# Three mixture-of-experts feed-forwards: from every expert over every token to slots sorted by expert

## The chip, the cores and the metric

The kernel is one program on one core of a Trainium2 chip. The core has a matmul engine (PE, TensorE), a vector engine (DVE), a scalar engine (ACT), a general engine (POOL, GpSimd) and a queue engine (SP) that issues most of the transfers; 16 DMA engines move data between HBM and the on-chip memory. The metric is device time in microseconds (us) of one execution, lower is better.

## The reference

A decoder of four layers works on `x` of 8 x 128 tokens (1024 tokens) and width 128, in float32. Each layer has an attention part, a cross part and a feed-forward. The feed-forwards of layers 1, 2 and 3 are mixtures of experts with the best two experts for each token:

```python
# layer 1: 16 experts, hidden 256, relu, biases
vals, idx = jax.lax.top_k(logits, 2)
w = jax.nn.softmax(vals - jnp.max(vals, axis=-1, keepdims=True), axis=-1)
cw = jnp.einsum('sbk,sbke->sbe', w, jax.nn.one_hot(idx, 16, dtype=x.dtype))
h = jax.nn.relu(jnp.einsum('sbd,edh->esbh', x, W1) + b1[:, None, None, :])
y = jnp.einsum('esbh,ehd->esbd', h, W2) + b2[:, None, None, :]
out = jnp.einsum('esbd,sbe->sbd', y, cw)
# layer 2: 8 experts, hidden 512, gelu, biases, residual inside; moe_out + y * dense_gates
# layer 3: 7 routed experts and 1 shared, hidden 512, gated:
_swiglu = lambda flat, g, u, d: (jax.nn.silu(flat @ g.T) * (flat @ u.T)) @ d.T
out = _swiglu(flat, shared_gate, shared_up, shared_down)
for e in range(7):
    routed = routed + combine[:, e:e + 1] * _swiglu(flat, routed_gate[e], routed_up[e], routed_down[e])
```

Layer 0's feed-forward (8 experts, hidden 64) has code of its own, `ffn0_stage`, which is not touched.

## The kernel before

The 1024 tokens lie in on-chip memory twice: `m.X` and the normalized `m.XN` with tokens on the partitions (128 tokens x 8 batches x 128), and `m.XNT`, the normalized one turned, with the width on the partitions. Twelve stages run one after another, each a block that all engines enter and leave together.

`expert_stage` (L1279) is called for layers 1, 2 and 3. `Route` multiplies `XNT` by the router's weights (L1260), and DVE finds each token's best two experts and builds `comb`, a table of a weight for each token and expert that is zero for the unchosen. Meanwhile PE already works, since the experts need only `XNT`: all experts are computed over all tokens, and `comb` is used only when a product is added to `X`.

The loop runs over pairs of experts (E/2 passes), and in a pass over four steps s: expert s//2 and half of the tokens s%2 (512 tokens). `up(s)` is FC matmuls with the expert's weights held and 512 tokens streamed (L1334; for the gated layer 3 also L1338), FC = 2, 4, 4 for layers 1, 2, 3. ACT applies the function to each result (L1377, or L1372, after which DVE multiplies at L1400). `to_down(s)` is 4 batches x FC matmuls of 128 x 128 x 128 (L1352). DVE adds each batch, weighted, to `X` (L1410). The order on PE is up 0, up 1, down 0, up 2, down 1, up 3, down 2, down 3, so PE has the next step's work while ACT and DVE finish the last one's.

SP fetches the weights of expert e (L1320) as soon as the one two experts back is done; the address comes from the loop counter. For layers 1 and 2 the experts' second bias is a small product of `comb`, turned, and `b2` (L1432 to L1457), added at the end. Then `Norm` computes the next `XN` and `XNT` (L305 to L331), except after layer 3, where SP stores `X` to `out`.

Of the kernel before, what the change touches and what calls it, by code (L numbers as in the profile page):

```python
# [17 lines left out]
U32 = mybir.dt.uint32  # L18
ACT = mybir.ActivationFunctionType
# [15 lines left out]
PAIRS, QUADS = 64, 16  # L35


class Steps:
# [82 lines left out]
class Model:  # L121


    def __init__(self, nc, ctx, dram):
# [23 lines left out]
        self.strict = lambda g, b: [(self.identb[:], bcast_mid(self.strictb[:], HG))]  # L148
        self.rel = sb("rel", [128, 2, D])
# [34 lines left out]
        self.sb, self.sem = sb, sem  # L184

# [501 lines left out]
class EarlyWork:  # L687
# [14 lines left out]
    def emit(self, block):  # L702
# [40 lines left out]
        def _(pool):  # L743
            pool.wait_ge(widened, 1)
# [433 lines left out]
class Route:  # L1178
# [6 lines left out]
    def __init__(self, nc, m, ctx, E, weight, kind, comb, rows=()):  # L1185
        self.nc, self.m, self.E, self.weight, self.kind, self.comb, self.rows = nc, m, E, weight, kind, comb, rows
        self.n = n = m.n_route
# [6 lines left out]
        self.ps = ctx.enter_context(nc.psum_tensor(f"logits{n}", [S, B, EP], F32))  # L1194

    def emit(self, block):
# [6 lines left out]
        def _(dve):  # L1203
# [28 lines left out]
            steps.done(dve, nc.vector.tensor_copy(indexf[:], index[:, :, 0:2]))  # L1232
            if kind in ("sigmoid", "softmax_all"):
# [12 lines left out]
            for k in range(2):  # L1246
# [4 lines left out]
            steps.done(dve, nc.vector.tensor_tensor(comb, comb, eq[:], ALU.add))  # L1251
            if kind == "softmax_all":

                steps.done(dve, nc.vector.memset(comb[:, :, E:E + 1], 1.0))
        self.comb_value = m.dve_steps.n

# [20 lines left out]
def expert_stage(nc, m, layer, routed, FC, kind, func, weights, rows=(), b2=None, gated=False, last=False,  # L1277
                 residual=None):
# [3 lines left out]

    E = 8 if gated else routed
    EP = 16 if E > 8 else 8
    E0, S0, U0, H0 = m.n_expert, 2 * m.n_expert, m.n_unit, m.n_hunit
    m.n_expert += E  # L1290
    m.n_unit += 2 * E * FC
    m.n_hunit += 2 * E * FC if gated else 0
# [3 lines left out]
    down = 2 * F if gated else F  # L1296
    with ExitStack() as ctx:  # L1297
        sb = lambda name, shape, dt=F32: ctx.enter_context(nc.sbuf_tensor(f"{name}_e{call}", shape, dt))
        comb = sb("comb", [S, B, EP])
        route = Route(nc, m, ctx, routed, m.w(f"{layer}_router"), kind, comb[:], rows)  # L1300
        W = [sb(f"W{i}", [128, down + F + (0 if gated else FC)]) for i in range(2)]
        hid = [sb(f"hid{i}", [128, FC, HALF]) for i in range(2)]
        silu = [sb(f"silu{i}", [128, HALF]) for i in range(2)]
        G = [ctx.enter_context(nc.psum_tensor(f"G{call}_{i}", [128, HALF], F32)) for i in range(2)]
        U = [ctx.enter_context(nc.psum_tensor(f"U{call}_{i}", [128, HALF], F32)) for i in range(2)] if gated else G
        Y = [ctx.enter_context(nc.psum_tensor(f"Y{call}_{i}", [S, B // 2, D], F32)) for i in range(2)]
# [3 lines left out]
        unit = lambda i, s, fc: i * (4 * FC) + (s * FC + fc)  # L1310

        order = [("up", 0), ("up", 1), ("down", 0), ("up", 2), ("down", 1), ("up", 3), ("down", 2), ("down", 3)]

        @block.sync
        def _(sp):
            with sp.Fori(0, E // 2) as i:  # L1316
                for e in range(2):

                    sp.wait_ge(m.y_done.sem, i * 4 + m.y_done.ended(S0 + 2 * e - 3))
                    sp.dma_start(W[e][:], weights[bass.ds(i * 2 + e, 1)].squeeze(0)).then_inc(m.w_loaded[e], 16)  # L1320

        @block.tensor
        def _(pe):
            with pe.Fori(0, E // 2) as i:
                def up(s):
                    e, half = s // 2, s % 2
                    if half == 0:
                        pe.wait_ge(m.w_loaded[e], i * 16 + 16 * (E0 // 2 + 1))
                    for fc in range(FC):
                        u = unit(i, s, fc)  # L1330
                        pe.wait_ge(m.act_done.sem, m.act_done.free(u + U0))
                        at = slice(fc * 128, (fc + 1) * 128)
                        cols = slice(half * HALF, (half + 1) * HALF)
                        t = nc.tensor.matmul(G[fc % 2][:], W[e][:, at], m.XNT[:, cols], start=True, stop=True)  # L1334
                        if gated:
                            pe.wait_ge(m.h_done.sem, m.h_done.free(u + H0))
                            at = slice(F + fc * 128, F + (fc + 1) * 128)
                            t = nc.tensor.matmul(U[fc % 2][:], W[e][:, at], m.XNT[:, cols], start=True, stop=True)  # L1338
                        t.then_inc(m.up_done.sem, 1)

                def to_down(s):
                    e = s // 2
                    last = unit(i, s, FC - 1)
                    if gated:
                        pe.wait_ge(m.h_done.sem, m.h_done.ended(last + H0))
                    else:
                        pe.wait_ge(m.act_done.sem, m.act_done.ended(last + U0))

                    pe.wait_ge(m.added.sem, m.added.free(i * 16 + (4 * (S0 + s) + 3)))
                    for b in range(B // 2):  # L1350
                        for fc in range(FC):
                            t = nc.tensor.matmul(Y[s % 2][:, b, :], hid[s % 2][:, fc, b * S:(b + 1) * S],  # L1352
                                                 W[e][:, down + fc * 128:down + (fc + 1) * 128],
                                                 start=(fc == 0), stop=(fc == FC - 1))
                    t.then_inc(m.y_done.sem, 1)

                for what, s in order:
                    (up if what == "up" else to_down)(s)

        @block.scalar  # L1360
        def _(act):
            with act.Fori(0, E // 2) as i:
                m.act_steps.enter(i, 1)
                m.load_table(act, func)
                m.act_steps.leave(E // 2)
                for s in range(4):
# [742 lines left out]
```

## Time and profile before

| | |
|---|---|
| time, median of 3 runs | 1525.89 us (1523.6 to 1533.68) |
| profiled execution, its own time | 1525.1 us |
| its span | 1523.3 us |
| PE busy | 1323.7 us (87%) |
| DVE busy | 885.7 us (58%) |
| ACT busy | 595.9 us (39%) |
| POOL busy | 447.9 us (29%) |
| granted clock of PE, mean | 0.873 of full speed |
| moved by DMA | 94.46 MB, mean 62 GB/s |

Busy time counts work only; a PE that is busy is not PE at its peak. A float32 matmul is recorded as two instructions, so x384 at L1334 are 192 matmuls, and the time of a matmul is twice the distance of two records. The granted clock is 1.00 at 2.4 GHz and 0.50 at 1.2 GHz. The three expert stages lie at about 679 to 808, 1016 to 1149 and 1343 to 1523 us of the span.

### The profile page before, as it was taken

What the parts mean: (1) busy time and instruction counts of PE and PEld (TensorE: products, weight loads), DVE (VectorE), ACT (ScalarE), POOL (GpSimd) and SP (SyncE); (2) the same over time, 40 slices, a digit from 0 to 9 for tenths busy, and PEclk for the clock granted to TensorE, in tenths of its full rate; (3) what the DMA queues carried; (4) which work ended last, traced back from release to release, by engine and by line L of the source; (5) the groups of instructions that cost most, each with busy time, mean ns of one, the idle gap of its engine ahead of it and who ended that gap; (6) DMA issues with size and microseconds to landing.
All of it is one profiled execution on the core that took longest, in us unless ns stands there. A gap on an engine that the chain in (4) does not pass through costs nothing. (4 is left out here: it accounts for less than half of the span.)

```text
span 1523.3 us, 31521 instructions
## 1 busy us (share of the span) xinstructions
PE 1323.7 (87%) x12561; PEld 905.6 (59%) x12569; DVE 885.7 (58%) x1642; ACT 595.9 (39%) x1343; POOL 447.9 (29%) x251
## 2 busy tenths in 40 slices
PE   3579889989879898979997967979998998689998
PEld 1268878888745554556773554546674545356665
DVE  7488888888656645663335844861125767453333
ACT  2434444444325434514332711744435654122221
POOL 5099989999454031010002101110001010000000
PEclk9657888887877899979997977989997979789999
DMA  2197677877510000001110000000100000011110
GB/s 96 44 239 215 204 205 208 211 210 207 193 28 2 2 0 1 2 14 31 39 28 1 2 1 1 1 29 28 41 14 1 2 1 1 1 42 42 41 41 14
DMA packets 47097, 94.46 MB, mean 62 GB/s; under 512 B 4848, under 2 KB 9216, under 8 KB 46720
## 3 DMA queue, kind: packets, MB, share of 16 engines
q1 hardware_dynamic: 46976, 92.76, 21.8%
q8 instruction: 87, 1.43, 0.4%
q14 instruction: 34, 0.28, 0.1%
HBM read 91.15 MB, written 1.59 MB: 61 GB/s over the span
## 5 line engine op out<-in xcount | busy, mean ns | idle before, releaser
L618 ACT ACTIVATE shifted_a<-scores,nmax_a 128x128 f32<-128x128 f32 x768 | 208.6, 387 | 87.9 <-DVE nmax_a L584 86.5
L1078 PE MATMUL decay<-delta,A_pairs 32*128 32x127 f32 x2048 | 176.3, 333 | 47.3 <-DVE small_pack L1172 19.5
L1153 ACT ACTIVATE decay<-decay 128x1016 f32<-128x1016 f32 x128 | 128.7, 1010 | 193.8 <-PE decay L1078 193.8
L1410 DVE SCALAR_TENSOR_TENSOR X<-Y,comb_e,X 128x128 f32<-128x128 f32 x256 | 72.1, 345 | 212.0 <-PE Y L1352 212.0
L1334 PE MATMUL G<-XNT,W_e 128*128 128x512 f32 x384 | 193.3, 614 | 1.6 <-DMA W_e<-L3f_w 1.1
L1078 PEld LDWEIGHTS decay<-delta,A_pairs 32*128 32x128 f32 x2048 | 153.7, 233 | 67.7 <-DVE small_pack L1172 24.7
L1352 PEld LDWEIGHTS Y<-W_e,hid_e 128*128 128x128 f32 x1536 | 179.1, 192 | 23.0 <-issue 19.1
L584 DVE TENSOR_REDUCE nmax_a<-scores 128x4 f32<-128x512 f32 x192 | 123.8, 686 | 110.4 <-PE scores L523 108.1
L325 POOL TENSOR_TENSOR rstd<-ve,neghalf 128x4 f32<-128x4 f32 x30 | 30.6, 1022 | 520.0 <-DVE ve L311 520.0
L1352 PE MATMUL Y<-W_e,hid_e 128*128 128x128 f32 x1536 | 179.2, 275 | 0.0
L1377 ACT ACTIVATE hid_e<-G,W_e 128x512 f32<-128x512 f32 x128 | 88.0, 687 | 127.4 <-PE G L1334 122.6
L590 DVE COPY PTs_a<-PT 128x512 f32<-128x512 f32 x192 | 123.6, 682 | 3.2 <-PE PT L531 3.1
L1334 PEld LDWEIGHTS G<-XNT,W_e 128*128 128x128 f32 x384 | 68.0, 194 | 83.3 <-issue 45.7
L531 PE MATMUL PT<-mamba_pack,shifted_a 128*128 128x128 f32 x768 | 113.0, 292 | 3.5 <-DVE PTs_a L590 2.7
L531 PEld LDWEIGHTS PT<-mamba_pack,shifted_a 128*128 128x128 f32 x768 | 87.8, 148 | 36.6 <-issue 20.8
L1064 POOL TENSOR_TENSOR pos_bias<-pos_bias,B 128x1024 f32<-128x1024 f32 x36 | 85.2, 2382 | 6.7 <-DMA pos_bias<-du_rows 6.4
L1372 ACT ACTIVATE silu_e<-G 128x512 f32<-128x512 f32 x64 | 38.2, 597 | 119.8 <-PE U L1338 119.8
L1400 DVE TENSOR_TENSOR hid_e<-silu_e,U 128x512 f32<-128x512 f32 x64 | 44.0, 688 | 66.4 <-ACT silu_e L1372 65.5
L523 PE MATMUL scores<-KH_a,QT_a 32*128 32x512 f32 x256 | 79.4, 698 | 0.6 <-POOL KH_a L507 0.5
L540 PEld LDWEIGHTS PO<-PTs_a,V 128*32 128x32 f32 x1536 | 36.9, 110 | 62.9 <-issue 33.2
L331 PE MATMUL norm_ps<-mamba_pack,XN 128*128 128x128 f32 x96 | 29.3, 425 | 46.9 <-DVE XN L315 46.4
L1338 PE MATMUL U<-XNT,W_e 128*128 128x512 f32 x128 | 66.7, 603 | 0.0
(329 smaller groups left out, 2016.9 us busy)
## 6 DMA issues: line engine op xcount, KB each, us to landing
pos_bias<-du_rows SPq DMA_DIRECT2D x72, 256.0 KB, 4.8
XN<-du_rows SPq DMA_DIRECT2D x38, 256.0 KB, 4.7
XNT<-du_rows SPq DMA_DIRECT2D x38, 256.0 KB, 4.8
O<-du_rows SPq DMA_DIRECT2D x36, 256.0 KB, 4.7
masked_cos<-du_rows SPq DMA_DIRECT2D x36, 256.0 KB, 4.7
masked_sin<-du_rows SPq DMA_DIRECT2D x36, 256.0 KB, 4.7
W_e<-L3f_w SPq DMA_DIRECT2D x8, 768.0 KB, 4.2
small_pack<-small SPq DMA_DIRECT2D x1, 4517.0 KB, 14.4
```

The lines of the kernel that those rows point to most:

```text
L523: nc.tensor.matmul(scores[u % 4][:], QT[rows, b * S:(b + 1) * S], KH[b % 2][rows, :, :], start=False, stop=True).then_inc(m.scored, 1)
L531: t = nc.tensor.transpose(PT[u % 2][:, j, :], shifted[u % 4][:, j, :], ident)
L584: nc.vector.tensor_reduce(nmax[:, u % 4, :], scores[u % 4][:], AX.X, ALU.min).then_inc(m.maxed, 1)
L590: nc.vector.tensor_copy(PTs[u % 4][:], PT[u % 2][:]).then_inc(m.pt_copied, 1)
L618: t = nc.scalar.activation(shifted[u % 4][:, j, :], scores[u % 4][:, j, :], ACT.Exp, scale=-1.0, bias=nmax[:, u % 4, j:j + 1])
L1064: nc.gpsimd.tensor_tensor(x, x, bcast_mid(B2[:, b * S:(b + 1) * S], PER), ALU.mult).then_inc(fed, 1)
L1078: t = nc.tensor.matmul(decay[k % DEEP][:, s, i, 1:S], A_pairs[strip, c, 4 * q + i, :, :].rearrange("p j n -> p (j n)"), delta[strip, c, b ...
L1153: nc.scalar.activation(x, x, ACT.Exp).then_inc(decayed, 1)
L1334: t = nc.tensor.matmul(G[fc % 2][:], W[e][:, at], m.XNT[:, cols], start=True, stop=True)
L1352: t = nc.tensor.matmul(Y[s % 2][:, b, :], hid[s % 2][:, fc, b * S:(b + 1) * S], W[e][:, down + fc * 128:down + (fc + 1) * 128], start=(fc ...
L1377: t = nc.scalar.activation(hid[s % 2][:, fc, :], G[fc % 2][:], func, bias=W[s // 2][:, down + F + fc:down + F + fc + 1])
L1410: nc.vector.scalar_tensor_tensor(out=x, in0=Y[s % 2][:, b, :], scalar=comb[:].rearrange("p b e -> p (b e)")[:, bass.ds(at, 1)], in1=x, op0 ...
```

## The change

`expert_stage` goes, and `sparse_stage` takes its place in all three layers; `ffn1_stage`, `block2` and `ffn3_stage` call it. Its steps:

1. **Places.** `Route` makes only one-hot rows of the two choices (`onehot`, 16 groups: 2 choices x 8 batches). Two bfloat16 matmuls count, for every expert, the tokens in earlier partitions and groups; ten DVE instructions in a chain turn this into `slot_i`, a row number for each token and choice, such that each expert's rows are contiguous and begin at a multiple of 128. Three more make `expert_i`, the expert of each block of 128 rows.
2. **Scatter.** POOL issues 16 indirect DMAs; each writes 128 rows of 512 bytes from `XN` (or `O` in layer 2) to rows of the HBM buffer `slots_x`.
3. **Loop over blocks.** The number of blocks is fixed at NB = E + (2048 - E)//128, the most that can be needed: 31, 23 and 22. SP reads the scattered rows back in groups of four blocks, PE turns them, DVE copies them (`XT`). For each block SP waits until block j - 3 is done, loads the block's expert number into a register and fetches that expert's weights into one of three buffers. PE does FC (gated: 2 FC) matmuls of 128 columns up and FC down.
4. **Return.** DVE copies four blocks' results, SP stores them to `slots_y`. After the last store POOL issues 16 indirect DMAs that gather each token's two rows into `back`, and DVE adds them, weighted, to `X`, two instructions for each batch.
5. **Dense parts.** The second bias of layers 1 and 2 is added to `X` ahead of the loop. In layer 3 the shared expert is computed over all 1024 tokens with 512 columns as before, between the router and the first block. `out` is stored in halves.

`slots_x` is zeroed once, by one DMA of 31 x 64 KB ahead of the relative-position table's, in the stage at about 420 us, where POOL also gets four memsets and one conversion.

```diff
-def expert_stage(nc, m, layer, routed, FC, kind, func, weights, rows=(), b2=None, gated=False, last=False,
-                 residual=None):
...
+def sparse_stage(nc, m, layer, routed, FC, kind, func, weights, source, rows=(), b2=None, gated=False, last=False,
+                 residual=None, affine=None):
...
+    NB = E + (2 * T - E) // 128
+    GROUPS = [range(q, min(q + 4, NB)) for q in range(0, NB, 4)]
...
+    DEEP, UPS, HIDS = 3, (2 if gated else 3), 3
...
         @block.sync
         def _(sp):
...
+            def fetch(j):
+                if j >= DEEP:
+                    sp.wait_ge(downed.sem, downed.at(j - DEEP + 1))
+                e = sp.value_load(expert_i[0:1, j:j + 1], min_val=0, max_val=E - 1)
+                sp.dma_start(W[j % DEEP][:], weights[bass.ds(e, 1)].squeeze(0)).then_inc(w_loaded[j % DEEP].sem, w_loaded[j % DEEP].by(16))
...
+            sp.wait_ge(listed.sem, listed.at(1))
+            for j in range(DEEP):
+                fetch(j)
+            sp.wait_ge(scattered.sem, scattered.at(16 * 16))
+            for q, js in enumerate(GROUPS):
+                rows = slots_x[js[0] * 128:(js[-1] + 1) * 128, :].rearrange("(j p) d -> p j d", p=128)
+                sp.dma_start(xs[:, js[0]:js[-1] + 1, :], rows).then_inc(slots_loaded[q].sem, slots_loaded[q].by(16))
+            stored = 0
+            for j in range(DEEP, NB):
+                fetch(j)
+                if j % 4 == 3 and j >= 7:
+                    store(stored)
+                    stored += 1
...
+        @block.gpsimd
+        def _(pool):
+            pool.wait_ge(m.slots_zeroed, 16)
+            pool.wait_ge(placed.sem, placed.at(1))
+            for b in range(B):
+                for k in range(2):
+                    g = k * B + b
+                    nc.gpsimd.indirect_dma_start(slots_x, bass.IndirectOffsetOnAxis(ap=slot_i[:, g:g + 1], axis=0),
+                                                 source[:, b, :], None).then_inc(scattered.sem, scattered.by(16))
+            pool.wait_ge(y_stored.sem, y_stored.at(16 * len(GROUPS)))
...
+            def up(j):
+                u = BESIDE + j
+                pe.wait_ge(w_loaded[j % DEEP].sem, w_loaded[j % DEEP].at(16 * (j // DEEP + 1)))
+                pe.wait_ge(turned_copied.sem, turned_copied.at(j // 4 + 1))
...
+                for fc in range(FC):
+                    at = slice(fc * 128, (fc + 1) * 128)
+                    t = nc.tensor.matmul(G[u % UPS][:, at], W[j % DEEP][:, at], x, start=True, stop=True)
...
+            turn(0)
+            for j in range(NB):
+                up(j)
+                if j % 4 == 1 and j // 4 + 1 < len(GROUPS):
+                    turn(j // 4 + 1)
+                if j >= 1:
+                    to_down(j - 1)
+            to_down(NB - 1)
...
+        def combine(dve, half):
+            for b in range(half * (B // 2), (half + 1) * (B // 2)):
+                x = m.X[:, b, :]
+                dve.wait_ge(gathered[b].sem, gathered[b].at(32))
+                weigh = lambda k: nc.vector.scalar_tensor_tensor(
+                    out=x, in0=back[:, k * B + b, :], scalar=route.wt[:, b, k:k + 1], in1=x, op0=ALU.mult, op1=ALU.add)
```

On SP, in layer 1's stage, the weights' issue before is a loop of two fetches whose address is arithmetic on registers (ISA); a row in brackets names what it waits for:

```order
L1316 UNCONDITIONAL_BRANCH
L1316 ISA
L1320 ISA [waits y_done]
L1320 DMA W_e<-L1f_w 128x514
L1319 REGISTER_ALU
L1320 ISA [waits y_done]
L1320 DMA W_e<-L1f_w 128x514
```

After, the same queue in the same stage, from the third fetch to the fifth:

```order
L1401 TENSOR_LOAD expert_i_s0
L1401 ISA x2
L1402 ISA
L1402 DMA W2_s0<-L1f_w 128x514
L1418 DMA xs_s0<-slots_x 128x4x128 [waits moe_scattered]
L1418 DMA xs_s0<-slots_x 128x4x128 x6
L1418 DMA xs_s0<-slots_x 128x3x128
L1401 TENSOR_LOAD expert_i_s0 [waits moe_downed]
L1401 ISA x2
L1402 ISA
L1402 DMA W0_s0<-L1f_w 128x514
L1401 TENSOR_LOAD expert_i_s0 [waits moe_downed]
```

The wait for the finished block now stands on a load of a number from on-chip memory into SP's register, and the fetch comes behind that load; there are 31 such fetches instead of 16.

On PE in the same stage, before, from step 0's up to step 1's down:

```order
L1334 MATMUL G_0<-XNT,W_e 128x512 [waits act_done]
L1331 REGISTER_ALU
L1334 MATMUL G_1<-XNT,W_e 128x512 [waits act_done]
L1349 REGISTER_ALU [waits act_done]
L1352 MATMUL Y_0<-W_e,hid_e 128x128 [waits added]
L1352 MATMUL Y_0<-W_e,hid_e 128x128 x7
```

After, blocks 3 and 4 of the loop and the downs between them:

```order
L1469 MATMUL G0_s0<-XT_s0,W0_s0 128x128 [waits moe_acted,moe_turned_copied,moe_w_loaded0_]
L1469 MATMUL G0_s0<-XT_s0,W0_s0 128x128
L1482 MATMUL Y0_s0<-W2_s0,hid2_s0 128x128 [waits moe_acted]
L1482 MATMUL Y0_s0<-W2_s0,hid2_s0 128x128
L1469 MATMUL G1_s0<-XT_s0,W1_s0 128x128 [waits moe_acted,moe_turned_copied,moe_w_loaded1_]
L1469 MATMUL G1_s0<-XT_s0,W1_s0 128x128
L1482 MATMUL Y0_s0<-W0_s0,hid0_s0 128x128 [waits moe_acted]
L1482 MATMUL Y0_s0<-W0_s0,hid0_s0 128x128
```

A fetched expert was used by 20 matmuls, 4 of them 512 columns wide; a fetched block is used by 4 matmuls of 128 columns, and every block's up waits for a fetch of its own.

On POOL, in the same stage, there was nothing between the norms; now the two lists stand there, ahead of the next norm's power:

```order
L1439 DMA slots_x<-XN,slot_i_s 3968x128 [waits moe_placed,slots_zeroed]
L1439 DMA slots_x<-XN,slot_i_s 3968x128 x15
L1445 DMA back_s<-slots_y,slot_i_s 128x128 [waits moe_y_stored]
L1445 DMA back_s<-slots_y,slot_i_s 128x128 x15
L349 UNCONDITIONAL_BRANCH
L354 TENSOR_TENSOR rstd<-ve,neghalf 128x4 [waits stats_ready] x2
```

The first list stands between the router and the first block, the second between the last block and the next norm.

## Rows read from the trace of the kernel before

**Rows 1.** Busy time by stretch: length, busy (instructions) by engine, PEclk, DMA share, GB/s.

```profile
682.00:798.00 116.00, 115.99 (x642) 81.56 (x643) 40.03 (x161) 44.99 (x73) 0.00 (x0) 0.99 0.12 33
1020.00:1139.00 119.00, 118.70 (x641) 80.01 (x642) 20.76 (x95) 50.14 (x73) 0.00 (x0) 0.99 0.09 29
1348.00:1519.00 171.00, 170.36 (x768) 107.02 (x768) 65.59 (x163) 44.31 (x73) 0.00 (x0) 0.98 0.09 31
```

**Rows 2.** Chain that ended last, in order of time: start, us, what.

```profile
1380.18 0.86 PE U L1338 x2
...
1386.19 7.14 PE Y L1352 x64
```

**Rows 3.** The timeline of layer 1's start: start, us, engine, line, what [idle before].

```profile
685.69 0.17 DVE L1232 CAST indexf_r<-index_r 128x16 f32<-128x16 uint32 x1
...
686.55 0.29 DVE L1248 TENSOR_TENSOR comb_e<-small_pack,indexf_r 128x128 f32<-128x128 f32 x1
```

**Rows 4.** The timeline where layers 2 and 3 have their two choices.

```profile
1022.11 0.17 DVE L1232 CAST indexf_r<-index_r 128x16 f32<-128x16 uint32 x1
...
1350.82 0.17 DVE L1232 CAST indexf_r<-index_r 128x16 f32<-128x16 uint32 x1
```

**Rows 5.** The timeline: second half's statistics after layers 1 and 2, last stores.

```profile
803.63 0.87 DVE L305 BATCH_NORM_STATS2 stats<-X 128x6 f32<-128x128 f32 x4
...
1144.35 0.87 DVE L305 BATCH_NORM_STATS2 stats<-X 128x6 f32<-128x128 f32 x4
...
1520.24 0.35 SPq L1939 DMA_DIRECT2D out<-X  x1
```

**Rows 6.** DMA issues: KB each, median us from issue to landing.

```profile
W_e<-L3f_w SPq DMA_DIRECT2D x8, 768.0 KB, 4.2
W_e<-L1f_w SPq DMA_DIRECT2D x16, 257.0 KB, 2.7
W_e<-L2f_w SPq DMA_DIRECT2D x8, 514.0 KB, 3.5
du_rows<-du SPq DMA_DIRECT2D x4, 256.0 KB, 2.6
...
rel_table<-tableT SPq DMA_DIRECT2D x1, 16.0 KB, 1.4
```

**Rows 7.** Line 1320 on SP: durations ns min/median/max.

```profile
L1320 SPq FUSED_REGOPS  x32: 46/46/52, 679.1 to 1476.9; - x32
L1320 SPq DMA_DIRECT2D W_e<-L1f_w x16: 332/333/371, 679.3 to 784.2; - x16
```

**Rows 8.** Groups of POOL, DVE and ACT by shape: busy us, mean ns.

```profile
L618 ACT ACTIVATE shifted_a<-scores,nmax_a 128x128 f32<-128x128 f32 x768 | 208.6, 387 | 87.9 <-DVE nmax_a L584 86.5
L325 POOL TENSOR_TENSOR rstd<-ve,neghalf 128x4 f32<-128x4 f32 x30 | 30.6, 1022 | 520.0 <-DVE ve L311 520.0
L1064 POOL TENSOR_TENSOR pos_bias<-pos_bias,B 128x1024 f32<-128x1024 f32 x36 | 85.2, 2382 | 6.7 <-DMA pos_bias<-du_rows 6.4
L720 DVE TENSOR_REDUCE table<-rel 128x32 f32<-128x256 f32 x1 | 0.4, 407 | 0.0
L1172 DVE TENSOR_TENSOR_SCAN h<-decay,pos_bias 128x1024 f32<-128x1024 f32 x18 | 40.8, 2278 | 6.1 <-ACT decay L1153 6.0
```

**Rows 9.** Busy time by stretch, in the scan stage and around layer 3's start.

```profile
161.00:166.00 5.00, 3.04 (x56) 2.60 (x57) 5.00 (x3) 2.42 (x5) 3.88 (x3) 1.00 0.68 199
166.00:170.00 4.00, 4.00 (x93) 3.60 (x88) 4.00 (x3) 1.10 (x2) 3.98 (x3) 0.57 0.86 235
182.00:187.00 5.00, 3.05 (x61) 2.70 (x64) 5.00 (x3) 3.42 (x6) 4.73 (x3) 1.00 0.63 200
187.00:198.00 11.00, 11.00 (x232) 9.91 (x228) 9.12 (x5) 2.56 (x4) 9.88 (x5) 0.53 0.92 229
1344.00:1353.00 9.00, 7.92 (x21) 5.25 (x22) 4.88 (x40) 2.33 (x4) 0.00 (x0) 0.50 0.48 177
```

**Rows 10.** The timeline of PE in the second of these stretches, its longest idle time.

```profile
185.16 1.16 PE L1078 MATMUL decay<-delta,A_pairs 32*128 32x127 f32 x16 [1.02 <-DVE h L1172]
```

More of the change, by code:

```diff
@@ L1245, in _ @@
                 steps.done(dve, nc.vector.tensor_tensor(wt[:, :, 1], wt[:, :, 0], tmp[:], ALU.mult))
-            for k in range(2):
+            for k in range(2 if self.onehot is None else 0):
                 out = comb if k == 0 else eq[:]
@@ L1296, in expert_stage @@
     down = 2 * F if gated else F
-    with ExitStack() as ctx:
[L1298 to L1306, printed above, removed]
-        norm = None if last else Norm(nc, m, ctx, m.X, m.XN)
-        block = ctx.enter_context(nc.Block())
+    WIDTH = down + F + (0 if gated else FC)
@@ L1322, in _ @@
         @block.tensor
         def _(pe):
[L1324 to L1328, printed above, removed]
-                    for fc in range(FC):
[L1330 to L1358, printed above, removed]
@@ new lines, in to_down @@
+            def to_down(j):
+                q = j // 4
+                pe.wait_ge(hidden.sem, hidden.at(BESIDE + j + 1))
+                if j % 4 == 0 and q >= 2:
+                    pe.wait_ge(y_copied.sem, y_copied.at(q - 1))
+                for fc in range(FC):
+                    t = nc.tensor.matmul(four(Y[q % 2])[:, j % 4, :], hid[j % HIDS][:, fc, :],
+                                         W[j % DEEP][:, down + fc * 128:down + (fc + 1) * 128],
+                                         start=(fc == 0), stop=(fc == FC - 1))
+                t.then_inc(downed.sem, downed.by(1))
@@ new lines, in shared_up, with shared_to_down @@
+            def shared_up(u):
+                half, fc = u // FC, u % FC
+                if u >= UPS:
+                    pe.wait_ge(hid_ready.sem, hid_ready.at(u - UPS + 1))
+                for ps, at in ((G, fc * 128), (U, F + fc * 128)):
+                    t = nc.tensor.matmul(ps[u % UPS][:], shared[:, at:at + 128], m.XNT[:, cols(half)], start=True,
+                                         stop=True)
+                t.then_inc(up_done.sem, up_done.by(1))
+            def shared_to_down(half):
+                pe.wait_ge(hid_ready.sem, hid_ready.at(FC * (half + 1)))
+                for b in range(B // 2):
+                    for fc in range(FC):
+                        t = nc.tensor.matmul(four(Y[half])[:, b, :], shared_hid[half][:, fc, b * S:(b + 1) * S],
+                                             shared[:, down + fc * 128:down + (fc + 1) * 128],
+                                             start=(fc == 0), stop=(fc == FC - 1))
+                t.then_inc(shared_down.sem, shared_down.by(1))
@@ L1431, in _ @@
+            if gated:
+                for u in range(UPS, 6):
+                    shared_up(u)
+                shared_to_down(0)
+                for u in range(6, 2 * FC):
+                    shared_up(u)
+                shared_to_down(1)
+                pe.wait_ge(begun.sem, begun.at(2))
+            else:
+                pe.wait_ge(comb_ready.sem, comb_ready.at(1))
                 for b in range(B):
@@ L1442, in _ @@
+                    t = nc.tensor.matmul(four(G[b // 4])[:, b % 4, :], combT[:, b * S:(b + 1) * S], b2, start=True,
+                                         stop=True)
                     if b % 4 == 3:
-                        t.then_inc(m.b2_done, 1)
-            @block.scalar
-            def _(act):
-                for half in range(2):
-                    act.wait_ge(m.comb_turned, k + half + 1)
-                    cols = slice(half * HALF, (half + 1) * HALF)
-                    nc.scalar.activation(combT[:, cols], norm.ps[0:EP, cols], ACT.Copy).then_inc(m.comb_copied, 1)
@@ L1452, in complete @@
[L1452 to L1460 removed]
+                        t.then_inc(b2_done.sem, b2_done.by(1))
@@ L1463, in ffn0_stage, with _ @@
+        if last:
+            @block.vector
+            def _(dve):
+                for half in range(2):
+                    combine(dve, half)
+        else:
+            norm.emit(block, combine)
 def ffn0_stage(nc, m):
```

344 lines of the change are left out of this document (246 added, 98 removed).

## The prediction

> **What bounds the kernel now.** I read the page's busy times first, then the busy time of the three expert stretches, because the change touches nothing else of weight. In [rows 1] PE is busy 115.99 of 116, 118.70 of 119 and 170.36 of 171 us at a clock of 0.98 to 0.99: these stages, 406 us together, are PE work at full rate, and DVE, ACT and the DMA engines (a share of 0.09 to 0.12) are cover. The chain of waits says the same of the last stage: nothing but PE from the first fetch to the last product. It also prices a matmul: one of 512 columns takes 0.86 us, and 32 of 128 columns take 7.14, that is 0.223 each [rows 2]. Cost goes by columns; a narrow matmul loses nothing.
>
> So less PE work would pay at once, and there is much less. A block is 4, 8 or 12 matmuls of 0.223 us: 0.89, 1.78 and 2.68 us, plus a turn of 0.22. That is 31 x 1.11 + 23 x 2.00 + 22 x 2.90 = 144 us, and 20.9 (16 x 0.86 + 32 x 0.223) for the shared expert: 165 us instead of 406. The question is what the loop waits for, and what has been put ahead of and behind it.
>
> **The fetch sets the block's period.** Before, one expert's fetch had 7 us or more of work beside it. Now block j's fetch starts when block j-3 is done. On PE the order is down(j-3), up(j-1), down(j-2), up(j), down(j-1). With L the time from "done" to "weights landed", and w one block's PE time, block j-1 is done L + w after block j-3, so the period is (L + w)/2 wherever that exceeds w. The landings are 2.7, 3.5 and 4.2 us [rows 6], from the issue on. Ahead of the issue come a semaphore and four small SP instructions (0.3 us, by 46 ns each in [rows 7]) and the new load of the expert's number into a register. No row shows such a load. It costs no less than a register operation, 0.05 us [rows 7], and hardly more than the shortest transfer there and back, 1.4 us [rows 6]; it is a round trip through memory, so I take 1.0, nearer the upper end. Then L = 4.0, 4.8 and 5.5 us.
>
> The DMA page of the Trainium skill (DMA: Bandwidth & Descriptors, Latency and other measured facts) gives a floor of about 0.6 us for such a load; by it the sum below would be an estimated 13 us lower (67 blocks x 0.4 / 2). No row here shows it.
>
> At full clock the periods are (4.0 + 1.11)/2 = 2.56, (4.8 + 2.00)/2 = 3.40 and (5.5 + 2.90)/2 = 4.20 us. At half clock PE's part doubles: 3.11, 4.40, and for layer 3 PE's own 5.80. ACT (0.39 us for each 128 x 128 piece [rows 8], 1.5 in a block of layer 2) and DVE stay below these and are cover.
>
> **Which clock.** PE is idle before the loop and starts at half rate: after the idle stretch ahead of layer 3 the clock is 0.50 although PE is busy 7.92 of 9 us [rows 9]. Then the loop keeps it busy 1.11 of 2.56 (43%), 59% and 69% of the time. The nearest rows are in the scan stage: twice, after 5 us in which PE was busy 3.04 and 3.05 us (61%), with no gap over about 1 us [rows 10], the clock went to 0.57 and 0.53 for the next 4 and 11 us, under a PE that was then busy throughout [rows 9]. So I put layer 1 mostly at half rate (3.0 us), layer 2 between (3.9) and layer 3 a quarter of the way (4.6). The first three blocks' weights wait already, so 28, 20 and 19 periods count: 84 + 78 + 87 = 249 us. All at full rate it would be 72 + 68 + 80 = 220, all at half 87 + 88 + 110 = 286.
>
> **The lists.** Each stage issues 16 scatters and 16 gathers from POOL, in a row, and the 16 scatters lie wholly ahead of the loop, the 16 gathers wholly behind: nothing else is left to do in layers 1 and 2. Let g be the time of one. It has no row. A whole SP issue takes 0.33 us [rows 7], a POOL pass over 128 x 1024 elements 2.38, and a small computed POOL instruction (a power of 128 x 4) 1.02 [rows 8]. POOL must work out 128 row addresses, so g is nearest to the last; with some dispatch I take 1.1, with 0.4 and 2.0 as ends. 96 x 1.1 = 106 us.
>
> **The fixed pieces.** Layer 1: `indexf` at 685.69 [rows 3]; two one-hots of 0.29 and the counting matmuls bring 687.1; the chain of ten is a scan (2.28 us for 1024, so 0.57), six of 256 elements at 0.41 [rows 8], three small at 0.17 and the waits between, 3.9 us: placed at 691.0. Then 16 g; 2.2 until the last scatter lands (between the small store's 1.4 and the 256 KB store's 2.6 [rows 6]); 2.7 to read the first slots, as for 257 KB; 2.0 for four turns and a copy; 10.3 until block 2 is done (two ups, a turn, a down at half clock 4.5, L, one block 1.8); 28 periods; 3.3 for the last copy and store; 16 g; 2.2; and 0.5 for two weighted adds. Apart from periods and lists that is 714.2, to be held against 803.63, where the second half's statistics start now [rows 5]: -89.4 us. Layer 2, with `indexf` at 1022.11 [rows 4], a chain of 2.9 and 15.5 until block 2 is done: 1054.7 against 1144.35 [rows 5], -89.7. Layer 3: `indexf` at 1350.82 [rows 4], placed at 1355.5. The shared expert's gates stand behind the placing on DVE, so its remaining 17.5 us of PE end near 1377, when the first slots arrive too (1355.5 + 17.6 + 2.2 + 2.7 = 1378): both hide each other. Then 1.3, 13.6 until block 2 is done, and at the end 3.3, 2.2, 0.5 and 3.1 from the last add to the end, as from 1520.24 now [rows 5]: 1384.4 against 1523.3, -138.9.
>
> **Edits at nothing.** The zeroing of `slots_x` (2 MB on SP's queue at 420 us) has until 430 before the table's store needs the queue; the table is used only in layer 1's attention. POOL's four memsets and conversion there stand beside a norm; about 1 us if that cover fails. `out` in halves is in the 3.1. The second bias, ahead of the loop now, lies under the scatter.
>
> **Sum.** -318.0 + 249 + 106 = +37 us. Against the profiled execution's 1525.1 (within 0.1% of the median 1525.89) that is **1562 us**, 2.4% slower: 240 us of PE work are gone, and transfers that nothing covers take their place.
>
> **Rivals.**
> *The lists are cheap.* The other side: if g is 0.4 the sum is -30, 1495 us. For: plain issues take 0.33. Against: those are issued by SP, not worked out on POOL. It decides at g = 0.71 (37/96 below 1.1); below 0.55 it is faster by over 1%.
> *The lists are dear.* g = 2.0 gives 37 + 86 = +123, 1648 us. For: POOL takes 2.38 on its large passes.
> *The clock stays up.* All periods at full rate: +8, 1533 us. For: the loops' gaps are about 1 to 1.5 us, and in the expert stages the clock once up stayed there. Against: the two falls in [rows 9], after gaps no longer.
> The Trainium skill's page TensorE: Matmul & The Clock Gate (HAM oscillation) ties the fall to an idle gap longer than these; this is the rival by that rule, and the falls in the scan stage speak against it.
> *Half clock throughout.* +74, 1599 us. For: layer 1's 43%. Against: layer 3's PE would be busy all the time at half rate, and in [rows 2] such a stretch runs at full rate.
> *The fetch's lead is longer.* A load of 2.0 us instead of 1.0 adds 67/2 = 33: 1595 us.
>
> **How the numbers follow.** The forecast's own range, with g from 0.9 to 1.3 at 0.2 x 96 = 19 us either way, is 1543 to 1581. Chances: the forecast 0.42, cheap lists 0.17, dear lists 0.12, clock up 0.13, half clock 0.10, long lead 0.06. The dear lists end above 1630, and the cheap ones under 1510, some of them above 1500. The range 1500 to 1630 leaves out about one in ten at each side. One per cent is about what a measurement can tell. Faster by over 1% (under 1511): 0.20, nearly all cheap lists. Within 1% (to 1541): 0.17, the clock that stays up and g near 0.8. Slower: 0.63.
>
> **What would show each step.** The 32 indirect DMAs on POOL between their first and last issue give g, 16 to a row with PE idle for about 22 us on either side in layers 1 and 2. The register load has a row on SP. The weights' landing will end PE's waits ahead of the ups, at periods near 3.0, 3.9 and 4.6 us, with granted clocks of some 0.6, 0.75 and 0.9. PE's busy time falls by about 200 us while the span does not. The forecast is wrong if g is below 0.7, if PE waits for something else than the fetch (SP held up by a store, ACT's order), or if the first list starts much later than 1 us after the places are there.

## The result and the profile after

The changed kernel took **1564.88 us** (median of 4 runs, 1561.79 to 1573.49) against 1526.11 of before beside it: a ratio of 1.0253, 95% interval 1.0224 to 1.0283. The forecast was 1562 and "slower". The profiled execution has a span of 1563.5 us, 40.2 over the 1523.3 of before.

PE's busy time fell by 173 us (to 1150.5), and the span grew. The busy time of the three block loops, first product to last, answers to [rows 1] (the same columns):

```profile
722.80:808.80 86.00, 58.23 (x275) 52.09 (x275) 9.55 (x14) 19.37 (x62) 0.00 (x0) 0.68 0.45 119
1088.20:1169.00 80.80, 54.85 (x387) 51.11 (x387) 7.38 (x11) 26.25 (x92) 0.00 (x0) 0.91 0.53 153
1430.90:1536.40 105.50, 79.60 (x546) 77.33 (x546) 20.89 (x33) 13.13 (x22) 0.00 (x0) 0.84 0.49 160
```

PE was busy 100% of its stretches; now it is busy 68, 68 and 75% of loops that take 272 us together, at granted clocks of 0.68, 0.91 and 0.84. What it waits for is in the timeline of PE in layer 3 (start, us, engine, line, what, idle before and its releaser):

```profile
1470.38 1.91 PE L1469 MATMUL G_s<-XT_s,W_s 128*128 128x128 f32 x8 [2.70 <-DMA W_s<-L3f_w]
1472.09 1.92 PE L1472 MATMUL U_s<-XT_s,W_s 128*128 128x128 f32 x8
1473.80 0.71 PE L1456 MATMUL turned_s<-mamba_pack,xs_s 128*128 128x128 f32 x4
1474.34 1.06 PE L1482 MATMUL Y_s<-W_s,hid_s 128*128 128x128 f32 x8
1475.23 1.06 PE L1469 MATMUL G_s<-XT_s,W_s 128*128 128x128 f32 x8
1476.13 1.06 PE L1472 MATMUL U_s<-XT_s,W_s 128*128 128x128 f32 x8
1477.02 1.06 PE L1482 MATMUL Y_s<-W_s,hid_s 128*128 128x128 f32 x8
1480.88 2.08 PE L1469 MATMUL G_s<-XT_s,W_s 128*128 128x128 f32 x8 [2.80 <-DMA W_s<-L3f_w]
```

Layer 3's blocks run in pairs: one wait for a fetch, then two blocks back to back, and the next wait ends about 10 us after the last. Here the first block's products run at half rate (1.91 us where the second's take 1.06). So it is after three of the loop's ten waits; after four the first group is slower in part (1.26 to 1.67 us), after three it is at full rate (1.16). The chain of waits shows the round trip that sets these 10 us: a block is done, SP loads the number, issues the fetch 0.7 us later, and the weights land (start, us, what):

```profile
1464.11 0.91 PE Y_s L1482 x8
...
1465.03 0.27 SPq L1401
...
1465.75 4.59 DMA W_s<-L3f_w
1470.38 1.91 PE G_s L1469 x8
1472.30 1.71 PE U_s L1472 x8
...
1476.14 4.70 DMA W_s<-L3f_w
```

Beside the loops stand the lists. Around layer 1's loop, the busy time ahead of and behind it, then POOL's first rows and its two groups:

```profile
696.40:722.80 26.40, 6.67 (x29) 5.15 (x29) 3.49 (x8) 1.17 (x2) 15.61 (x16) 0.50 0.36 112
808.80:833.80 25.00, 0.01 (x1) 0.00 (x0) 7.62 (x26) 0.00 (x0) 16.20 (x17) 0.50 0.18 50
```

```profile
697.97 0.96 POOL L1439 DMA_INDIRECT slots_x<-XN,slot_i_s  x1 [0.30 <-issue]
699.24 0.96 POOL L1439 DMA_INDIRECT slots_x<-XN,slot_i_s  x1 [0.30 <-issue]
...
715.63 0.96 POOL L1439 DMA_INDIRECT slots_x<-XN,slot_i_s  x1 [0.30 <-issue]
```

```profile
L1439 POOL DMA_INDIRECT slots_x<-XN,slot_i_s x32: 954/958/1247, 696.4 to 1424.1; - x32
L1445 POOL DMA_INDIRECT back_s<-slots_y,slot_i_s x48 | 45.4, 946 | 312.7 <-DMA slots_y<-xs_s 299.0
```

One list every 1.25 to 1.28 us, 0.95 busy and 0.30 of issue, 16 in a row. PE is busy 6.7 of the 26.4 us ahead of the loop and idle in the 25 us behind it. The rows by which the lead and the landings were sized: the register load on SP (ns min/median/max) and the issues (KB, median us to landing), to be held against [rows 6, 7]:

```profile
L1401 SPq TENSOR_LOAD <-expert_i_s x76: 262/268/1012, 697.0 to 1525.6; - x76
L1401 SPq FUSED_REGOPS  x76: 152/152/181, 697.5 to 1525.9; - x76
L1401 SPq SEQ_ASSERT  x76: 18/18/33, 697.8 to 1526.1; - x76
```

```profile
W_s<-L3f_w SPq DMA_DIRECT2D x22, 768.0 KB, 4.5
W_s<-L2f_w SPq DMA_DIRECT2D x23, 514.0 KB, 3.9
W_s<-L1f_w SPq DMA_DIRECT2D x31, 257.0 KB, 2.8
...
back_s<-slots_y,slot_i_s POOLq DMA_INDIRECT x48, 2.5
```

Where the time stands, from `indexf` to the second half's statistics (layers 1, 2) or to the end (layer 3), as in [rows 3 to 5]. Of after, from the timeline of DVE:

```profile
689.16 0.17 DVE L1270 CAST indexf_r<-index_r 128x16 f32<-128x16 uint32 x1
...
833.81 0.87 DVE L334 BATCH_NORM_STATS2 stats<-X 128x6 f32<-128x128 f32 x4
...
1056.45 0.17 DVE L1270 CAST indexf_r<-index_r 128x16 f32<-128x16 uint32 x1
...
1193.97 0.87 DVE L334 BATCH_NORM_STATS2 stats<-X 128x6 f32<-128x128 f32 x4
...
1398.77 0.17 DVE L1270 CAST indexf_r<-index_r 128x16 f32<-128x16 uint32 x1
```

| stage | before | after | change | forecast |
|---|---|---|---|---|
| layer 1 | 117.9 | 144.7 | +26.7 | +29.8 |
| layer 2 | 122.2 | 137.5 | +15.3 | +23.5 |
| layer 3 | 172.5 | 164.7 | -7.8 | -16.3 |
| outside the three | | | +6.0 | 0 |

### The profile page after: what moved, and what is told of

Its sections match the earlier page's. It is cut to its first block and busy times, and to the rows that moved or that the text cites. A ratio compares the mean times of both kernels' runs of the same rounds, so it can differ in the third digit from the quotient of the medians.

```text
span 1563.5 us, 29276 instructions
## 1 busy us (share of the span) xinstructions
PE 1150.5 (74%) x11843; PEld 842.7 (54%) x11843; DVE 847.0 (54%) x1477; ACT 523.2 (33%) x1316; POOL 540.7 (35%) x352
## 5 line engine op out<-in xcount | busy, mean ns | idle before, releaser
L1115 PE MATMUL decay<-delta,A_pairs 32*128 32x127 f32 x2048 | 179.7, 338 | 46.8 <-DVE small_pack L1209 18.4
L1445 POOL DMA_INDIRECT back_s<-slots_y,slot_i_s x48 | 45.4, 946 | 312.7 <-DMA slots_y<-xs_s 299.0
L1469 PE MATMUL G_s<-XT_s,W_s 128*128 128x128 f32 x484 | 92.6, 343 | 81.9 <-DMA W_s<-L1f_w 27.8
L1469 PEld LDWEIGHTS G_s<-XT_s,W_s 128*128 128x128 f32 x484 | 77.8, 241 | 94.0 <-DMA W_s<-L1f_w 33.5
L1564 ACT ACTIVATE hid_s<-G_s,W_s 128x128 f32<-128x128 f32 x154 | 45.6, 366 | 164.2 <-PE G_s L1469 164.2
L1482 PE MATMUL Y_s<-W_s,hid_s 128*128 128x128 f32 x484 | 81.1, 316 | 0.3 <-ACT hid_s L1564 0.3
L1610 DVE COPY xs_s<-Y_s 128x512 f32<-128x512 f32 (+2 forms) x20 | 13.3, 663 | 120.6 <-PE Y_s L1482 120.6
L1482 PEld LDWEIGHTS Y_s<-W_s,hid_s 128*128 128x128 f32 x484 | 75.4, 233 | 0.8 <-ACT hid_s L1564 0.7
L360 PEld LDWEIGHTS norm_ps<-mamba_pack,XN 128*128 128x128 f32 x96 | 16.2, 169 | 104.8 <-DVE XN L344 98.5
L536 POOL TENSOR_TENSOR KH_a<-KT_a,small_pack 128x512 f32<-128x512 f32 x24 | 24.8, 1040 | 125.3 <-PE scores L552 101.5
```

What stands on the lines that cost most here:

```text
L1115: t = nc.tensor.matmul(decay[k % DEEP][:, s, i, 1:S], A_pairs[strip, c, 4 * q + i, :, :].rearrange("p j n -> p (j n)"), delta[strip, c, b ...
L1445: nc.gpsimd.indirect_dma_start(back[:, g, :], None, slots_y, bass.IndirectOffsetOnAxis(ap=slot_i[:, g:g + 1], axis=0)).then_inc(gathered[b ...
L1469: t = nc.tensor.matmul(G[u % UPS][:, at], W[j % DEEP][:, at], x, start=True, stop=True)
L1482: t = nc.tensor.matmul(four(Y[q % 2])[:, j % 4, :], hid[j % HIDS][:, fc, :], W[j % DEEP][:, down + fc * 128:down + (fc + 1) * 128], start= ...
L1564: t = nc.scalar.activation(hid[j % HIDS][:, fc, :], G[j % UPS][:, fc * 128:(fc + 1) * 128], func, bias=W[j % DEEP][:, down + F + fc:down + ...
```

## The experiments

Theory 1: the fetch's round trip sets the loops' periods. Theory 2: the lists lie uncovered at 1.26 us each. Theory 3: the half rate after many of the waits costs time too. The kernels below are the changed one with the edit shown, unless said otherwise; deep and deep_again have six weight buffers in layers 1 and 2 and five in layer 3, and deep_early, half_rows and late_stores add an edit to that kernel. The first column of numbers is the median of the runs; loops are measured in one profiled execution, from the first product to the last:

| kernel | us | loops 1, 2, 3 | sum |
|---|---|---|---|
| after | 1564.9 | 86.0, 80.8, 105.5 | 272 |
| two_buffers | 1852.3 | 171.8, 178.1, 216.0 | 566 |
| early_number | 1534.6 | 76.5, 74.5, 100.3 | 251 |
| filler | 1553.3 | 79.4, 79.5, 94.3 | 253 |
| half_lists | 1514.1 | 88.0, 79.6, 104.9 | 272 |
| four_buffers | 1480.9 | 56.2, 58.6, 72.2 | 187 |
| deep | 1452.0 | 48.5, 48.6, 65.0 | 162 |
| deep_again | 1453.7 | 46.3, 49.1, 64.6 | 160 |
| deep_early | 1455.9 | 50.0, 48.5, 65.6 | 164 |
| half_rows | 1453.5 | 48.9, 49.2, 65.5 | 164 |
| late_stores | 1448.4 | 40.6, 45.6, 64.7 | 151 |

**More buffers (deep).**

```diff
-    DEEP, UPS, HIDS = 3, (2 if gated else 3), 3
+    DEEP, UPS, HIDS = (5 if gated else 6), (2 if gated else 3), 3
...
-        back = sb("back", [S, 16, D])
+        back = xs[:, 0:16, :]
```

> Six weight buffers instead of three in layers 1 and 2, five in layer 3 (the gathered rows take the place of the slots' rows to make room). Theory 1, the fetch's round trip sets the period: 3.5, 4.6 and 5.2 us from done to landed are then spread over five or six blocks, so that PE's own work bounds the loop, near 1.2, 2.1 and 3.0 us a block instead of 2.7, 3.65 and 5.05, with the clock at full rate; the three loops take about 150 us instead of 274 and the time falls to 1440 to 1480. Rival, the DMA engines' bandwidth: landings get longer as fetches overlap, the periods stay above 2, 3 and 4 us, time 1510 to 1540. Rival, the clock: it stays at half rate and PE's own work is then 2.2, 4.0 and 5.8 us a block; layer 3 gains nothing, time 1540 to 1565. Rival, something else than the fetch (ACT, SP held by a store): no change, 1565.

Measured: 1451.99 us, ratio to before 0.9518 (0.9498 to 0.9538). Busy time of the three loops:

```profile
722.00:770.00 48.00, 39.22 (x273) 36.69 (x274) 9.55 (x14) 19.38 (x62) 0.00 (x0) 0.89 0.73 197
1046.60:1095.20 48.60, 46.58 (x387) 45.30 (x387) 7.38 (x10) 26.23 (x92) 0.00 (x0) 0.97 0.71 221
1358.20:1423.30 65.10, 64.31 (x546) 63.77 (x546) 20.86 (x32) 13.13 (x22) 0.00 (x0) 0.96 0.71 235
```

PE is busy 82, 96 and 99% of them, the clock is up, and the periods are 1.56, 2.11 and 2.95 us, PE's own in layers 2 and 3. The same products and the same bytes: the 113 us that went were waiting for the round trip and the half rate that came with it, 110 of them in the loops. The bandwidth rival falls where PE's own work is now the period, in layers 2 and 3: the DMA share rose from 0.5 to 0.7 and the landings did get longer (3.1, 5.2 and 5.7 us for layers 1 to 3), but behind PE's work. Layer 1 misses the expected 1.2 us a block, since PE still waits 8.5 us for fetches there; the three loops take 162 us where about 150 were expected. With more buffers the change is faster than the kernel before; with its three it was slower.

**Two and four buffers.**

```diff
-    DEEP, UPS, HIDS = 3, (2 if gated else 3), 3
+    DEEP, UPS, HIDS = 2, (2 if gated else 3), 3
```

> Two weight buffers in every layer instead of three. Theory 1's law gives L + w for a block: 4.6, 6.6 and 8.1 us with PE at full rate and some 5.5, 7.6 and 9.8 with bursts at half rate, so loops of 473 to 560 us instead of 272: the time is 1765 to 1850. Rival, something else than the fetch sets a good part of the period: below 1700.

Measured: 1852.28 us, ratio 1.2144 (1.2117 to 1.2171). Periods 5.5, 7.7 and 9.8 us at clocks of 0.53, 0.63 and 0.67, within 0.2 us in each layer of what was expected of the law with bursts at half rate. The time is 2 us over the range's end.

```diff
-    DEEP, UPS, HIDS = 3, (2 if gated else 3), 3
+    DEEP, UPS, HIDS = 4, (2 if gated else 3), 3
...
-        back = sb("back", [S, 16, D])
+        back = xs[:, 0:16, :]
```

> Four weight buffers in every layer instead of three. Theory 1 has a law for n buffers: the period is (L + w) / (n - 1), with L = 3.5, 4.6 and 5.2 us from done to landed and w = 1.11, 2.00 and 2.90 us of PE, wherever that exceeds w. With four it is 1.5, 2.2 and 2.7 us, the last below PE's 2.9: loops of 48, 51 and 65 us, nearly those with six and five buffers (48.5, 48.6 and 65.0), time 1452 within 8. Rival, a fetch's landing grows with those beside it and the gain goes by the number of buffers: a third to a half of the 113 us, 1508 to 1527.

Measured: 1480.9 us, ratio 0.9726 (0.9698 to 0.9754). Both expectations missed, and it lies between them: periods 1.81, 2.55 and 3.28 instead of 1.5, 2.2 and 2.9. The DMA issues say about half of why: the fetches, more of which overlap, land later (layer 3 first):

```profile
W_s<-L3f_w SPq DMA_DIRECT2D x22, 768.0 KB, 5.7
W_s<-L2f_w SPq DMA_DIRECT2D x23, 514.0 KB, 4.5
W_s<-L1f_w SPq DMA_DIRECT2D x31, 257.0 KB, 3.0
```

With these landings the law gives (0.7 + 3.0 + 1.11) / 3 = 1.60, 2.40 and 3.10, each 0.15 to 0.2 short of what was measured. The law's L is no constant, since it grows as fetches overlap, and why the rest is missing stays open.

**The load ahead of the wait (early_number).**

```diff
+                e = sp.value_load(expert_i[0:1, j:j + 1], min_val=0, max_val=E - 1)
                 if j >= DEEP:
                     sp.wait_ge(downed.sem, downed.at(j - DEEP + 1))
-                e = sp.value_load(expert_i[0:1, j:j + 1], min_val=0, max_val=E - 1)
```

> The load of the expert's number into a register stands ahead of the wait for the free buffer, instead of behind it. Theory 1: the lead from done to issue falls by the load, the register operations and the check, 0.43 of 0.7 us, and with the fetch on the path twice in each pair of blocks' period the time falls by 67 x 0.43 / 2 = 14 us, to about 1551. Rival, the load's duration is on nobody's path, since PE waits for two fetches at once: within 3 us of 1565.

Measured: 1534.64 us, ratio to before 1.0049 (1.0024 to 1.0075), 30 us less than after where 14 were expected. The loops gave 21 of it, and the two traces divide these: PE's waits for fetches fell from 79.0 to 64.7 us, the 14 that were expected, and its busy time in the loops from 192.7 to 185.1, the same products at a slightly higher clock (0.75, 0.93 and 0.85 for 0.68, 0.91 and 0.84). PE in layer 3, its first product after three waits:

```profile
1438.62 2.08 PE L1469 MATMUL G_s<-XT_s,W_s 128*128 128x128 f32 x8 [2.35 <-DMA W_s<-L3f_w]
...
1460.42 1.16 PE L1469 MATMUL G_s<-XT_s,W_s 128*128 128x128 f32 x8 [2.18 <-DMA W_s<-L3f_w]
1468.05 1.17 PE L1469 MATMUL G_s<-XT_s,W_s 128*128 128x128 f32 x8 [2.00 <-DMA W_s<-L3f_w]
```

The other 9 lie outside the loops, where the code is the same, 5 of them ahead of layer 1's first list (691.5 us for 696.4). This is most likely the scatter told of under "Edits at nothing", and not the edit. With both edits together (deep_early):

> Both edits: six and five weight buffers, and the expert's number loaded ahead of the wait. With this many buffers the lead is on nobody's path any more where PE is busy 96 and 99% of the loop (layers 2 and 3); in layer 1 PE still waits 8.5 us in all for fetches, so at most 5 us are to be had: 1445 to 1453. Rival, SP's own work for each fetch is layer 1's bound: then moving the load ahead changes nothing, 1452.

Measured: 1455.9 us, ratio 0.9539 (0.9515 to 0.9564), and no loop clearly shorter than with the buffers alone: 164 us in all for 160 and 162, the time 2 to 4 us longer and over the expected range. PE waited 10.3 us for fetches in layer 1, not less than the 8.5, so the load wasn't what held layer 1.

**The clock alone (filler).**

```diff
-                pe.wait_ge(w_loaded[j % DEEP].sem, w_loaded[j % DEEP].at(16 * (j // DEEP + 1)))
...
+                for _ in range(10 if j >= DEEP and j % 2 == 1 else 0):
+                    nc.tensor.matmul(G[u % UPS][:, 0:128], m.w("ident"), x, start=True, stop=True)
+                pe.wait_ge(w_loaded[j % DEEP].sem, w_loaded[j % DEEP].at(16 * (j // DEEP + 1)))
```

> Ahead of each odd block's wait for its weights (where PE is idle now, 2.4 to 3 us for each pair of blocks) stand 10 more products of 128 columns into the bank that the block's first product overwrites. Theory 3, the clock at half rate in the bursts costs time: with PE kept busy it stays up, layer 3's pair falls from 10.1 towards 5.2 + 2.9 = 8.1 us, layer 2's from 7.3 towards 6.6, layer 1's hardly, 35 us in all at most, 15 to 35 us: 1530 to 1550. Rival: the half rate hides behind the fetch, no change, 1565. Rival: the added products, 2.2 us at full and 4.5 at half rate, end later than the fetch and push each pair: slower than 1565.

Measured: 1553.34 us, ratio 1.0167 (1.0143 to 1.0192): 12 us less than after, under the expected 15 to 35. The granted clock is 0.98 in all three loops, and they are 19 us shorter (6.6, 1.3, 11.2). The first list of this execution starts 8 us later than in after, in code that the edit doesn't touch, which makes up the difference. So the half rate costs about 19 of the 110 us between three buffers and six and five, most of it in layer 3, and products that nobody uses shorten this kernel, since they fill waits.

**Half of the lists (half_lists).** The kernel leaves out each token's second expert: its rows are neither scattered nor gathered nor added. The waits are changed to match.

```diff
             for b in range(B):
-                for k in range(2):
+                for k in range(1):
...
-                for k in range(2):
+                for k in range(1):
...
-                steps.done(dve, weigh(0))
-                weigh(1).then_inc(combined.sem, combined.by(1))
+                weigh(0).then_inc(combined.sem, combined.by(1))
```

> Leaves out the scatters and gathers of each token's second expert and its weighted add: 48 list DMAs instead of 96; blocks, fetches and products stay. Theory 2, the lists lie uncovered at 1.26 us each: 16 fewer in each of layers 1 and 2, 8 gathers in layer 3, and up to 1 or 2 of layer 3's 8 scatters before the shared expert's work becomes the cover's end: 40 x 1.26 = 50, plus 1 to 3, plus 3 for the weighted adds at most: about 1512. Rival, the lists wait for each other's landings or for the rows' transfers, not for POOL's own work: a list then costs more or less than 1.26 and the fall is under 40 or over 60.

Measured: 1514.14 us, ratio 0.9918 (0.9901 to 0.9935): 51 us less than after, where 53 were expected; of the 48 lists left out 40 stood uncovered, 40 x 1.26 = 50, and the loops stayed. In layer 3 the 8 scatters saved only 1.7 us between first list and first turn (24.2 to 22.5), since the shared expert then ends last. Theory 2 holds where nothing covers the lists: they are paid for one by one.

**Half of the rows (half_rows).** On the kernel with six and five buffers; it leaves out the rows of the upper 64 partitions, in the scatters (shown) and in the gathers alike.

```diff
-                    nc.gpsimd.indirect_dma_start(slots_x, bass.IndirectOffsetOnAxis(ap=slot_i[:, g:g + 1], axis=0),
-                                                 source[:, b, :], None).then_inc(scattered.sem, scattered.by(16))
+                    nc.gpsimd.indirect_dma_start(slots_x, bass.IndirectOffsetOnAxis(ap=slot_i[0:64, g:g + 1], axis=0),
+                                                 source[0:64, b, :], None).then_inc(scattered.sem, scattered.by(16))
...
```

> Six and five buffers, and every scatter and gather moves the rows of 64 partitions instead of 128: half of the rows are left out, the number of lists stays. If a list's price goes by its rows, 0.95 us falls to about 0.48 and the spacing from 1.26 to 0.78 us: 80 uncovered lists save 38 us, 1414. If it is a price for the instruction, 1452 stays. Between them, a fixed part f and a part by rows: the spacing tells f.

Measured: 1453.54 us, ratio 0.9511 (0.9479 to 0.9543), no change that the runs can tell: the shorter lists should give 80 x 0.066 = 5 us, and the two runs lie 6 us apart. What can be told is POOL's group:

```profile
L1439 POOL DMA_INDIRECT slots_x<-XN,slot_i_s x32: 887/892/1173, 698.2 to 1356.2; - x32
```

64 rows less take 0.066 us off 0.958. By these two points, a straight line through them being an estimate, a row costs about 1 ns and the instruction 0.83 us, and 0.30 of issue comes to it.

**Layer 3 alone (layer3_only).** Layers 1 and 2 call the experts' stage of before.

```diff
-    sparse_stage(nc, m, "L1f", 16, 2, "softmax_two", ACT.Relu, m.dram["L1f_w"], m.XN,
+    expert_stage(nc, m, "L1f", 16, 2, "softmax_two", ACT.Relu, m.dram["L1f_w"],
...
```

> The change in layer 3 alone; layers 1 and 2 by the experts' loop of before. By the traces layer 1's stage lost 26.7 us and layer 2's 15.3, and layer 3's gained 7.4: time 1526 - 7 = 1519, within 4. Rival, the gains and losses read from the two traces belong to something upstream, and layer 3 by itself gains nothing or loses: 1526 or more. The forecast's own terms gave layer 3 a gain of 16: 1510.

Measured: 1522.32 us, ratio 0.9967 (0.9951 to 0.9982): a gain of 2.7 to 7.5 us by the interval, beside the -7.8 of the table and the 16 of the forecast's own terms. In its trace layer 3's stage, from `indexf` at 1356.34 to the end at 1520.8, takes 164.5 us as in after, 8.0 less than before; but it starts 5.5 us later than in the trace of before, in code that is the same. So the stage's gain is that of the table, and part of it is lost in what stands ahead. Layers 1 and 2 are where the change loses.

**Stores later (late_stores), and the kernel with more buffers once more (deep_again).** In the kernel with six buffers PE still waited 8.5 us for fetches in layer 1. SP's timeline in that kernel shows the order:

```profile
730.32 3.72 SPq L1402 DMA_DIRECT2D W_s<-L1f_w  x4
735.00 0.38 SPq L1408 DMA_DIRECT2D slots_y<-xs_s  x1
736.15 3.94 SPq L1402 DMA_DIRECT2D W_s<-L1f_w  x4
```

```diff
-                if j % 4 == 3 and j >= 7:
+                if j % 4 == 3 and j >= 11:
```

> The kernel with six and five buffers, and each group's rows stored one group of four blocks later. With six buffers fetch(8) needs block 2 to be done, but stands on SP's queue behind the store of blocks 0 to 3, which needs block 3 and its copy; so every fourth fetch is late and three follow it in a burst. If that is why PE still waits 8.5 us for fetches in layer 1's loop, its 48.5 us fall by 5 to 8, layers 2 and 3 by 0 to 2, and the time by 5 to 9 against the same kernel without this edit. Rival, the bytes bound layer 1 (DMA share 0.73 there): no change, within 3 us.

> The kernel with six and five buffers once more, beside the one with later stores, so that both stand against the same runs of before: 1452 within 4, since nothing is edited.

Measured: 1448.36 us, ratio 0.9462 (0.9438 to 0.9485), against 1453.68 and 0.952 (0.9501 to 0.954) without the edit. Layer 1's loop is 40.6 us instead of 46.3 to 48.5, as expected, and layer 2's 45.6 instead of 48.6 to 49.1, more than the 2 us expected at most. The stores held up fetches whose buffers were free, and the rival, that layer 1 is bound by its bytes, falls: its DMA share went up, to 0.83. Layer 1's busy time now:

```profile
725.60:766.20 40.60, 36.12 (x275) 33.67 (x275) 9.55 (x14) 19.43 (x62) 0.00 (x0) 0.96 0.83 235
```

This is the fastest version measured: 5.4% under before. What is left of its blocks in layers 2 and 3 is PE's own work, and in layer 1 all but 4.2 us of waits for fetches. By an estimate its 80 uncovered lists still cost 80 x 1.26 = 101 us.

## Why the prediction was right, by its steps

**The total** is right to 3 us, and that it is so close is luck: the loops took 16 us less than their terms, the lists 15 more, and 6.0 us more stand outside the stages, where the forecast put nothing. The mechanism, a fetch's round trip that PE waits for and lists that nothing covers, is what the runs show.

**The fetch's period**: right as a mechanism, shown by two, four and six buffers. The sizes: the register load was taken as 1.0 us and is 0.27, so the lead from done to issue is 0.7 (1465.03 to 1465.75 in layer 3's chain) and not 1.3, worth 67 x 0.6 / 2 = 20 us. The landings were 2.8, 3.9 and 4.5 for 2.7, 3.5 and 4.2, which costs (28 x 0.1 + 20 x 0.4 + 19 x 0.3) / 2 = 8 of them again. The Trainium skill's page DMA: Bandwidth & Descriptors (Latency and other measured facts) has a floor of 0.6 us for this load; the row's 0.27 is below it, and the row decides. Even spacing was wrong in layer 3: its blocks come in pairs behind one wait. By the law that leaves the mean period as it was, but makes each wait twice as long.

**Which clock**: 0.6, 0.75 and 0.9 were expected and 0.68, 0.91 and 0.84 granted. The order of layers 2 and 3 was wrong: I went by the busy share, 59 and 69%. Waits over 2 us are what layer 3 has always (ten of ten, up to 2.97) and layer 2 seldom (5 of 16). But the length of a wait doesn't settle it either: layer 1, with 5 of 20 over 2 us, has the lowest clock, and the longest wait of the three loops, 3.44 us in layer 2, was followed by products at full rate (1.16 us for the first group). What decides the clock between these loops stays open. Layer 3's period of 4.8 us is 0.2 over the forecast, layer 2's 3.5 is 0.4 and layer 1's 2.8 is 0.2 under it. From the slots' landing to the last product the three are 88.0, 82.8 and 107.2 us where the terms gave 96.3, 95.5 and 102.3: **16 us less in sum**.

**The lists**: 1.26 us each for 1.1, since POOL's part was about right (0.95 for 1.02) and the 0.30 of issue between two was sized at 0.08. That is **15 us more**. In layers 1 and 2 they lie uncovered as said. The nearest row came close, but not for the reason given: the price is nearly all for the instruction, not for its 128 row addresses. The rivals on the lists took all 96 as uncovered. In layer 3 the shared expert covers the scatters as soon as they get shorter, as half_lists showed, so with g = 0.4 the forecast's own terms give about -20 and not -30 (80 x 0.7 = 56 and 1 for layer 3, off +37), and the time is that of before near g = 0.65, not 0.71.

**The fixed pieces**: layer 1's one-hots, now bf16 and written with a stride, took 0.61 us each instead of 0.29, the first list started 1.06 us after the places were there, and the placing took 6.4 us from `indexf` for 5.3. The last copy and store took 2.9 for 3.3 (2.7 in layer 3). In layer 3 the first slots landed at 1429.1 and the shared expert ended near 1427.5: both hide each other, as forecast.

**Edits at nothing**: between the stages the code is nearly that of before, yet the profiled execution is 6.0 us longer there, 3.5 of it ahead of layer 1. The zeroing of `slots_x` (9.6 us to its landing) is not the cause: early_number has all of it, and its turned table at 428.2 us is earlier than the 429.7 of before (after: 432.5). The first list of layer 1 starts anywhere from 688.9 (two_buffers) to 704.5 us (filler) in eleven executions with the same instructions ahead of it. What makes this scatter stays open. Two single traces can differ by it ahead of the changed code, so starts and spans of one trace are a weak witness; lengths of stages and loops, and medians of several runs, are a better one.

**The rivals**: cheap and dear lists fell with 1.26. Half clock throughout fell with 0.91 and 0.84. The clock that stays up fell too: the rule of the Trainium skill's page TensorE: Matmul & The Clock Gate (HAM oscillation) ties the fall to an idle gap longer than any in layer 3's loop. This trace doesn't agree: there three bursts after waits of 2.70, 2.80 and 2.97 us began at half rate. The longer lead fell with the load's 0.27. PE's busy time fell by 173 us and not by 200, as more of the products ran at half rate.

## To carry to other kernels

A loop that fetches by a computed number has the round trip (wait, load, issue, landing) on its path until the buffers cover it. With L from done to landed, w the matmul engine's work for a block and n buffers, the period was near (L + w) / (n - 1) here, or up to 0.2 us above it with four buffers, as L grows when fetches overlap. So count the buffers before giving up the idea; two or three more turned 2.5% slower into 5% faster. The lists here cost nearly the same with 64 rows as with 128, so price a design by the number of its lists first. Look on a shared queue for a store that waits ahead of a fetch that needn't.

## What the runs showed of the hardware

An indirect DMA of 128 rows of 512 bytes takes 0.95 us on POOL, one of 64 rows 0.89, with 0.30 us between two, and lands in 2.5 us (gather). A register load from SBUF takes 0.27 us on SP. In two loops in which PE was busy 68% the granted clock was 0.68 and 0.91, in one with 75% it was 0.84, and more matmuls in the waits brought 0.98 in all three and a shorter kernel. Fetches of 768 KB land in a median of 5.7 us with four buffers and 4.5 with two or three.
